# A reordered prologue, with the first two edge chunks made by GpSimd, in a graph-attention layer

### What is the reference?

```python
h = maximum(layernorm(x), 0) @ W            # x: 8192x128, W: 128x128
s1, s2 = h @ a[:128], h @ a[128:]
e = leaky_relu(s1[:, None] + s2[None, :], negative_slope=0.2)
attention = softmax(where(adj > 0, e, -9e15), axis=1)   # adj: 8192x8192 int32, 0 or 1
out = x + elu(attention @ h)
```

### Which lines change?

1. GpSimd makes the edge bytes of chunks 0 and 1 (`first_edges(pool, q)`), after its last normalised group and before its first low part. The semaphore `edge_dve` becomes `edge_made`.
2. GpSimd normalises with four `tensor_scalar` (multiply and add, 128x128 each) a group in place of two `tensor_tensor` of 128x512.
3. `s2_turn` transposes straight from PSUM, and the ScalarE copy `s2_rows` goes behind it.
4. The s1 parts 1 to 3 have places of their own in `s1_turned`, one spread and one copy together, and are turned behind `codes(0, 0)`.
5. ScalarE spreads the weights (`spread_wa`) and makes the row factors (`row_factors`, relu and exp) in place of VectorE's `weights_end` and `constants`. The variance is computed with one operation fewer.
6. VectorE evacuates groups 9 and 10 too, and does the low parts of 0, 9, 11, 13, 14, 15 in place of 0, 2, 4, 14. The orders of ScalarE, VectorE and TensorE are rewritten to match.

```diff
-        DVE_EVACS = (11, 13, 15)
-        LOW_DVE = (0, 2, 4, 14)
+        DVE_EVACS = (9, 10, 11, 13, 15)
+        LOW_DVE = (0, 9, 11, 13, 14, 15)
...
@@ gpsimd
-                pool.tensor_tensor(hn[:, gr % 4, :, :], x_sb[:, gr // GP, :, gr % GP, :], along(7), ALU.mult)\
-                    .then_inc(scaled, 1)
-                pool.wait_ge(scaled, i + 1)
-                pool.tensor_tensor(hn[:, gr % 4, :, :], hn[:, gr % 4, :, :], along(3), ALU.add)\
-                    .then_inc(hn_pool, 1)
+                for g in range(NQ):
+                    b = NQ * gr + g
+                    ins = pool.tensor_scalar(hn[:, gr % 4, g, :], x_sb[:, gr // GP, g, gr % GP, :], ln[:, 7, b:b + 1],
+                                             ln[:, 3, b:b + 1], ALU.mult, ALU.add)
+                ins.then_inc(hn_pool, 1)
...
+            for q in range(2):
+                first_edges(pool, q)
...
@@ scalar
-                act.wait_ge(s2_mm, i + 1)
+                act.wait_ge(s2_turned_parts, i + 1)
...
-            signs(0, 0, (0,))
-            s2_rows(2)
-            s2_rows(3)
-            signs(0, 0, (1, 2))
+            signs(0, 0, (0, 1, 2, 3))
...
-            signs(0, 0, (3,))
+            s2_rows(2)
...
+            s2_rows(3)
             high_parts(0)
...
@@ vector
-                dve.wait_ge(s2_copied, i + 1)
+                dve.wait_ge(s2_mm, i + 1)
...
-                              s2row[:, 512 * i:512 * (i + 1)].rearrange("p (t b k) -> p t k b", b=32, k=NK))\
+                              s2_ps[i % 2][:, :].rearrange("p (t k b) -> p t k b", b=32, k=NK))\
...
-            s2_turn(0)
-            s1_turn(0)
-            evacuate((11,))
-            s1_copy(0)
-            first_edges(0)
-            evacuate((13,))
-            s2_turn(1)
-            evacuate((15,))
-            s2_turn(2)
-            s2_turn(3)
-            s2_largest()
-            s1_turn(1)
-            s2_shifts()
-            first_edges(1)
-            s1_copy(1)
...
+            evacuate((9,))
+            evacuate((10,))
+            s2_turn(0)
+            evacuate((11,))
+            s1_turn(0)
+            weights_largest()
+            evacuate((13,))
+            s2_turn(1)
+            evacuate((15,))
+            s1_copy((0,))
+            bound()
+            s2_turn(2)
+            column_means()
+            s2_turn(3)
+            s2_largest()
+            s2_shifts()
...
+            codes(0, 0)
             dve.wait_ge(bscaled_ready, 1)
             scaled_factors(0)
-            codes(0, 0)
+            masks(0, 0, first=True)
+            s1_turn(1)
+            low(0)
+            scaled_factors(1)
             s1_turn(2)
-            low(0)
-            masks(0, 0, first=True)
-            scaled_factors(1)
-            column_means()
-            s1_copy(2)
+            scaled_factors(2)
             s1_turn(3)
-            scaled_factors(2)
             scaled_factors(3)
-            low(2)
-            s1_copy(3)
+            codes(0, 1)
+            s1_copy((1, 2, 3))
             scaled_factors(4)
-            codes(0, 1)
-            low(4)
             scaled_factors(5)
...
```

More of the change, by code:

```diff
@@ L122, in build @@
         s1col = sb("s1col", [P, NB], f32)
-        small = sb("small", [P, 13], f32)
+        small = sb("small", [P, 20], f32)
         hn_t_high = sb("hn_t_high", [P, G // 2, NK * P], f32)
@@ L156, in build @@
         stats = early[:, NQ * P + 8 * NB:NQ * P + 14 * NB].rearrange("p (b i) -> p b i", i=6)
-        s1_turned = early[:, NQ * P + 14 * NB:NQ * P + 22 * NB].rearrange("p (t a) -> p t a", a=32)
-        later = NQ * P + 22 * NB
+        s1_turned = early[:, NQ * P + 14 * NB:NQ * P + (14 + 8 * XP) * NB].rearrange("p (t a) -> p t a", a=32)
+        later = NQ * P + (14 + 8 * XP) * NB
         w_t, w_sq, colmean_rep, ones = [early[:, later + P * i:later + P * (i + 1)] for i in range(4)]
@@ L287, in by_node, with by_quarter @@
             return bank_[:, :].rearrange("f (g t b) -> f t g b", g=NQ, t=NK)
-        def by_quarter(row, i):
-            return row.rearrange("p (g t) -> p g t", g=NQ)[:, :, NK * XP * i:NK * XP * (i + 1)]
+        def by_quarter(row, parts):
+            return row.rearrange("p (g t) -> p g t", g=NQ)[:, :, NK * XP * parts[0]:NK * XP * (parts[-1] + 1)]
         def pool_groups(gr):
@@ L335, in low_part, with first_edges, edges @@
             return eng.tensor_tensor(lo, uv32[gr % UVR][w], hi, ALU.subtract)
+        def first_edges(eng, q):
+            eng.wait_ge(adj_landed[q], 256)
+            if q >= 2:
+                eng.wait_ge(code_ready, q - 1)
+            eng.tensor_scalar(edge[:, q % 2, :], raw_slot[q].rearrange("p s c -> p (s c)"),
+                              0.0, float(EDGE), ALU.is_gt, ALU.mult).then_inc(edge_made, 1)
+        def edges(eng, n, par):
+            for s2 in range(2):
+                q = 2 * par + s2
+                if isinstance(n, int) and n == 1:
+                    eng.wait_ge(adj_landed[q], 384)
+                else:
+                    eng.wait_ge(adj_landed_pool[q], 128 * n - 128)
+                if s2 == 0:
+                    eng.wait_ge(code_ready, CH * n + 2 * par)
+                eng.tensor_scalar(edge[:, :, 2 * s2 * CC:(2 * s2 + 2) * CC].rearrange("p h (s c) -> p s h c", c=CC),
+                                  raw_rows[q].rearrange("p s (h c) -> p s h c", c=CC),
+                                  0.0, float(EDGE), ALU.is_gt, ALU.mult).then_inc(edge_made, 1)
         @block.sync
@@ L379, in _ @@
                     pool.tensor_copy(sel[:, g, q, :], ident[:, 32 * g:32 * g + 32]).then_inc(ident_ready, 1)
[L382 to L385, removed]
+            for gr in POOL_GROUPS:
                 pool.wait_ge(rstd_ready, gr // GP + 1)
@@ L489, in s2_rows, with spread_wa @@
                                ACT.Copy).then_inc(s2_copied, 1)
+            def spread_wa():
+                act.wait_ge(pe_weights, 3)
+                act.activation(wa_rep[:, :, :], misc_ps[:, 128:130].rearrange("p (i o) -> p i o", o=1)
+                               .to_broadcast([P, 2, 32]), ACT.Copy).then_inc(wa_ready, 1)
             root(0)
[L493 to L504, removed]
+            normalise(0)
+            normalise(1)
+            spread_wa()
+            root(1)
+            evacuate(0)
+            evacuate(1)
+            normalise(4)
+            evacuate(2)
+            normalise(5)
+            evacuate(3)
+            root(2)
+            evacuate(4)
+            normalise(8)
+            evacuate(5)
+            evacuate(6)
+            normalise(9)
+            root(3)
+            evacuate(7)
+            evacuate(8)
+            normalise(12)
+            normalise(13)
+            s2_rows(0)
+            evacuate(12)
+            act.wait_ge(weights_step, 3)
+            act.activation(small[:, 3:4], small[:, 2:3], ACT.Sqrt, scale=float(F)).then_inc(bound_root, 1)
             act.wait_ge(minus_one, 1)
[L506 to L509, removed]
+            act.activation(small[:, 11:12], small[:, 7:8], ACT.Exp)
+            evacuate(14)
+            s2_rows(1)
             act.wait_ge(s1bias_ready, 1)
             act.wait_ge(s2_copied, 2)
-            signs(0, 0, (0,))
-            s2_rows(2)
-            s2_rows(3)
-            signs(0, 0, (1, 2))
+            signs(0, 0, (0, 1, 2, 3))
             def den_highs(h):
@@ L528, in s1_columns, with row_factors @@
                 ins.then_inc(s1col_ready, 1)
+            def row_factors():
+                act.wait_ge(s1col_ready, 1)
+                for i in range(2):
+                    act.activation(zmax[:, i, :], s1col[:, :], ACT.Relu, scale=(2 * i - 1) * (1.0 - ALPHA),
+                                   bias=small[:, 18 + i:19 + i]).then_inc(zmax_ready, 1)
+                act.wait_ge(zmax_ready, 2)
+                act.activation(a_plus[:, :], zmax[:, 0, :], ACT.Exp, scale=-1.0).then_inc(aexp_ready, 1)
+                act.activation(a_minus[:, :], zmax[:, 1, :], ACT.Exp, scale=-1.0).then_inc(aexp_ready, 1)
             def high_parts(gr):
@@ L568, in _ @@
             high_parts(8)
+            row_factors()
             signs(0, 3, (0, 1))
@@ L620, in _ @@
             dve.memset(small[:, 7:8], -1.0).then_inc(minus_one, 1)
-            dve.memset(small[:, 9:10], -1.0).then_inc(minus_one, 1)
-            dve.memset(small[:, 10:11], -ALPHA).then_inc(minus_one, 1)
+            for i, factor in enumerate((-1.0, -ALPHA, ALPHA - 1.0, 1.0 - ALPHA)):
+                dve.memset(small[:, 12 + i:13 + i], factor).then_inc(minus_one, 1)
             step = [0]
@@ L640, in variances @@
                         dve.wait_ge(x_started[g], 16)
-                    for m in range(GP * i, GP * (i + 1)):
-                        ins = dve.bn_stats(stats[:, NQ * m + g, :], x_sb[:, m // GP, g, m % GP, :])
+                    for m in range(GP):
+                        ins = dve.bn_stats(stats[:, NQ * (GP * i + m) + g, :], x_sb[:, i, g, m, :])
                 after(ins)
@@ L646, in variances @@
```

(106 more changed lines are left out.)

79 lines of the change are left out of this document (37 added, 42 removed).

### What does the profiler show before the change?

The page is one execution under the profiler, slowest core; times in us unless marked ns, Lnnn a source line. Parts: engine busy times, 40 slices in busy tenths (PEclk is TensorE's granted clock), DMA queues, the critical chain, the costliest instruction groups (busy, mean ns, idle before and its releaser), DMA issues.

```text
span 990.8 us, 24322 instructions
## 1 busy us (share of the span) xinstructions
PE 955.6 (96%) x8489; PEld 837.6 (85%) x8613; DVE 876.3 (88%) x1187; ACT 640.8 (65%) x814; POOL 729.5 (74%) x1028
## 2 busy tenths in 40 slices
PE   4878999999999999999999999999999999999997
PEld 3467888888888888888888888888888888888886
DVE  7799998899888988898899888988998889889984
ACT  5867677666666776666666776666667766666670
POOL 5359987768787877777887768778877877778800
PEclk9999999999999999999999999999999999999999
DMA  7455688879987888889888779888988988898820
GB/s 250 187 193 213 232 316 321 309 264 329 344 304 254 337 313 311 302 296 330 300 318 296 298 276 347 296 316 292 342 291 295 329 304 290 306 346 298 295 106 16
DMA packets 92605, 281.43 MB, mean 284 GB/s; under 512 B 48432, under 2 KB 56752, under 8 KB 60848
## 3 DMA queue, kind: packets, MB, share of 16 engines
q0 software_dynamic: 76800, 251.84, 69.8%
q1 hardware_dynamic: 15792, 29.44, 8.0%
HBM read 276.89 MB, written 4.19 MB: 284 GB/s over the span
## 4 chain that ended last, share of the span: by engine, by line
PE 90%; DVE 5%; issue 1%; POOL 1%; ACT 1%; DMA 1%; SPq 0%; DVEq 0%
PE acc_plus L1075 45%; PE acc_minus L1076 44%; POOL uv L335 1%; DVE uv L642 1%; PE work L1032 1%; DMA uv<-in_x_dram 1%; DVE hn L887 0%; DVE edge L770 0%; DVE plus L790 0%; DVE code L780 0%; SPq L277 0%; DVE uv L335 0%; PE acc_minus L996 0%; DVE uv L709 0%; ACT uv L534 0%
## 5 line engine op out<-in xcount | busy, mean ns | idle before, releaser
L1075 PE MATMUL acc_plus<-uv,plus 128*128 128x258 f16 x4096 | 905.4, 274 | 8.6 <-POOL uv L335 7.7
L1076 PE MATMUL acc_minus<-uv,minus 128*128 128x258 f16 x4096 | 905.2, 274 | 0.0
L271 POOL DMA_DIRECT2D raw<-in_adj_dram x960 | 664.9, 715 | 173.2 <-DVE edge L770 132.1
L430 ACT ACTIVATE code<-s2row,s_now 128x1024 int8<-128x1024 f32 x480 | 508.7, 1136 | 63.7 <-DVE plus L790 62.7
L1075 PEld LDWEIGHTS acc_plus<-uv,plus 128*128 128x128 fp8e4 x4096 | 401.7, 98 | 58.8 <-POOL uv L335 9.4
L1076 PEld LDWEIGHTS acc_minus<-uv,minus 128*128 128x128 fp8e4 x4096 | 401.7, 98 | 49.0
L770 DVE TENSOR_SCALAR edge<-raw 128x4096 uint8<-128x4096 int32 x124 | 280.4, 2303 | 9.2 <-issue 9.1
L790 DVE STREAM_TRANSPOSE plus<-code 128x1024 uint32<-128x1024 uint32 x128 | 159.4, 1245 | 56.8 <-PE acc_minus L1076 51.9
L780 DVE SCALAR_TENSOR_TENSOR code<-code,edge 128x1024 uint32<-128x1024 uint32 x128 | 157.2, 1228 | 8.0
L460 ACT ACTIVATE hn<-hn 128x256 f32<-128x256 f32 x32 | 13.3, 417 | 206.5 <-DVE hn L834 206.5
L795 DVE TENSOR_SCALAR minus<-plus 128x1024 uint32<-128x1024 uint32 x128 | 89.9, 702 | 4.4
(11 more groups left out here) (117 smaller groups left out, 308.3 us busy)
## 6 DMA issues: line engine op xcount, KB each, us to landing
raw<-in_adj_dram POOLq DMA_DIRECT2D x960, 256.0 KB, 4.6
raw<-in_adj_dram SPq DMA_DIRECT2D x64, 128.0 KB
raw<-in_adj_dram SPq DMA_DIRECT2D x32, 256.0 KB
uv<-in_x_dram SPq DMA_DIRECT2D x16, 256.0 KB, 5.5
hn<-in_x_dram SPq DMA_DIRECT2D x32, 128.0 KB, 3.7
out_dram<-hn SPq DMA_DIRECT2D x32, 128.0 KB, 4.2
w_sb<-in_L_gnn_W_dram SPq DMA_DIRECT2D x1, 64.0 KB, 3.2
a_sb<-in_L_gnn_a_dram SPq DMA_DIRECT2D x2, 0.5 KB, 3.2
```

What stands on the lines that cost most here:

```text
L271: eng.dma_start(raw_rows[q][32 * g:32 * g + 32, s, :], adj_view[g, q // 2, 2 * (q % 2) + s, n, :, :, :]).then_inc(landed, 16)
L430: act.activation(code[:, slot, s * CC:(s + 1) * CC], s2row[:, h * CC:(h + 1) * CC], ACT.Sign, bias=bias).then_inc(signs_ready, 1)
L1075: pe.matmul(acc_plus[par][:, 0:2 * R], plus8[slot][:, gr % NT, k, :], uv[:, j, 0:2 * R], **ends)
L1076: ins = pe.matmul(acc_minus[par][:, 0:2 * R], minus8[slot][:, gr % NT, k, :], uv[:, j, UW:UW + 2 * R], **ends)
```

### How long did it take before?

| | before |
|---|---|
| time, median of 3 | 993.59 us |
| profiled execution | 992.82 us |
| its span | 990.8 us |
| PE busy | 955.6 us (96%) |
| VectorE (DVE) busy | 876.3 us (88%) |
| GpSimd (POOL) busy | 729.5 us (74%) |
| ScalarE (ACT) busy | 640.8 us (65%) |
| PE's share of the chain that ended last | 90% |

### Did it help?

Change in run time: +0.92%.

The changed kernel takes 1001.99 us (median of 4 runs, 1001.7 to 1002.74) against 993.62 us on the same chip: ratio 1.0092, 95% interval 1.0073 to 1.0111. It is slower by 8.4 us; I had forecast 988.0 us.

A forecast was written before the change was run, and what follows sets the result against it. It took VectorE to set the prologue's pace, with TensorE's loop untouched: 5 us from VectorE's chain plus 2 from the s2 chain and shorter front, minus 1.5 for GpSimd and contention, gives 5.5 us, 988.0 us, range 983.5 to 993.5.

The forecast's parts named there:

- an edge pass of 4096 is an estimated 8 us, the two 16 us, so they fill the gap: GpSimd's prologue: at 2 ns an element both edge passes fit the 13.75 us idle before its low parts, ending near 52 us.
- 1 or 2 us: GpSimd in the prologue: expected not to undo the gain but to take 1 or 2 us of it; 1.5 us in the sum.
- VectorE sets the pace: Prologue from about 30 us: VectorE bounds it, busy 9.93 of 10 us from 50 to 60 us.
- The sum of the gain: Prologue: 5 us from VectorE's chain, 2 from the s2 chain and shorter front, minus 1.5 for GpSimd and contention: 5.5 us.
- 4 to 6 us: VectorE's first scaled group in the prologue: estimated to come this much earlier, most of it reaching the first pair's end.
- the s2 chain: Prologue: a ScalarE copy leaves this chain, its wait 2.40 us; with the shorter front counted as 2 us gained.
- The loop did not change: Loop behind the prologue: TensorE's and untouched, so the whole effect is how much earlier pair 1 starts.
- GpSimd ends near 95 us in place of 104.7: GpSimd's low parts in the prologue: 26 in place of 28, at about 1.6 us, end near 95 us instead of 104.7.
- The way to the other side that I named: Integer-to-byte pass takes GpSimd 15 us or more, low parts 13 us late, pair ends 3 to 5 us later: 997 us; slower 0.12.

### Why was the prediction wrong?

The main cause of the outcome: the two edge passes that went to GpSimd take it 13.99 us each, and so the low parts, without which TensorE's first products cannot begin, come late: GpSimd's from 63.70 us in place of 51.09, behind the passes themselves (58.96 us) and behind VectorE multiplies that the passes hold. With the two passes given back to VectorE and all else of the change kept, the kernel took 982.45 us, with low parts from 45.55 us. The passes thus cost 19.5 us (18.6 with each kernel set against the kernel before on its own chip), and the other parts of the change, which gain 10.3 us, could not make up for it.

**The step that failed: "an edge pass of 4096 is an estimated 8 us, the two 16 us, so they fill the gap".** I took the rate of GpSimd's tensor_tensor on fp32, 1.04 us for 512 elements, 2 ns each, for a tensor_scalar from int32 to bytes. That measured 13.99 us for 4096, 3.4 ns an element, against VectorE's 2.28 us. The two passes ran 27.96 us in a gap that was 13.75 us before and 15.0 us with the passes off GpSimd. From this the rest of the step fell too: the passes were to end near 52 us and ended at 58.96 us. No row of the kernel before had GpSimd on this kind of operation, so the range should have reached much further up. The Trainium skill (GPSIMD Engine Reference, 4.1 Engine selection) calls GpSimd's one-input elementwise work roughly line-rate against VectorE; here it was 6.1 times VectorE's time, and the measurement decides.

**"1 or 2 us" for contention with VectorE: too small by far.** While a GpSimd pass ran, VectorE's tensor_scalar operations from SBUF to SBUF with more than one element a partition did not run beside it but ended with it: 9.23 us in place of 0.29 for a 128x128 multiply, 12.37 in place of 0.23 for one of 128x4. Those of one element were not held (0.14 and 0.15 us). The operation that joins edges and signs to codes, with two SBUF inputs, was held too: 12.42 us in place of 1.22 when the multiplies were out of its way. Transposes from PSUM (0.71 us) were not. The Trainium skill (SBUF — State Buffer, Who interferes with whom) states this as an exclusive lock on a port pair that GpSimd shares with VectorE, held for the whole instruction, and names the same kinds of VectorE operation; the rows of the two multiplies agree, ending within 0.1 us of the passes, while the two-input operation ended 1.5 us ahead of the pass's recorded end. What it costs: with the two multiplies made by ScalarE the kernel took 998.04 us, 4.0 us less. The remaining 15.6 of the 19.5 us is not attributed further by that run, since its code operation was still held. There the low parts began 0.8 us behind the end of the passes, once more after a wait for ScalarE, so that run does not tell GpSimd's own lateness from VectorE's. The next two do.

**The holding alone is not the main cause, though the changed kernel's chain of waits runs through it.** Two ways lead from the passes to the first product, and they end close together: GpSimd itself is free at 58.96 us, and VectorE's held multiply ends at 58.99 us, with 4.7 us of exp and scaling behind it until GpSimd can begin. The first product needs a low part of each engine; GpSimd's ended at 65.24 us and VectorE's at 65.80 us. Taking one way off leaves the other. With each pass cut into 16 pieces VectorE's multiplies took 0.45 and 0.23 us and its first scaled group began 11.7 us earlier than in the changed kernel, yet the time was 1001.13 us. GpSimd had become slower (33.77 us for the passes) and its low parts began at 64.42 us. The opposite test: with both passes on VectorE and GpSimd just waiting until 60.96 us before its first low part, the kernel took 997.54 us. Idle or busy, a late GpSimd costs the same.

**"VectorE sets the pace" was true of the kernel before, and did not carry over.** There GpSimd's low parts of the second group waited for ScalarE, and ScalarE for VectorE's scaling. GpSimd in the timeline, then ScalarE's wait from 30 to 130 us (total, times, longest):

```profile
56.40 2.28 POOL L335 TENSOR_TENSOR uv<-hn,uv 128x512 f16<-128x512 f32 x2 [3.77 <-ACT uv L534]
```
```profile
ACT uv L534 <- DVE hn L887: 4.9, 3, 3.8
```

GpSimd had slack then, and I priced its work as if the slack stayed. Once it is late, the others wait for it: TensorE's first product needs the first low part, the s1 matmul stands behind that product, and VectorE's s1 transpose waits for it (15.41 us when GpSimd was made to wait). In all kernels with the changed order the span behind the start of GpSimd's low parts was 935.0 to 937.6 us, while that start moved over 18.9 us. So a start 12.6 us late is to be costed nearly in full, and not at 1 or 2 us.

**The sum of the gain was loose as well.** The terms that I listed for VectorE ahead of the first scaled group are 4.7, 1, 2 and 2.4 us less 1.4 us, some 8.7 us, and I took 4 to 6 us from them without a reason; then I counted the s2 chain once more, within another 2 us. What the changed kernel did there was the reverse: its first scaled group came 11.6 us later (60.30 against 48.69 us).

**What was right.** The loop did not change: TensorE is busy 100.00 us of the 100 from 150 to 250 us in both. The other edits gain: with the passes back on VectorE the kernel took 982.45 us, 10.3 us less than before, and the first scaled group began at 43.14 us, 5.55 us earlier. That this lies within my 4 to 6 us is luck, since 4.7 us of the terms behind that figure were the two passes, which were still in VectorE's way there; I had the other edits too small. I did not split the gain among them. "GpSimd ends near 95 us in place of 104.7" came as 92.0 us there, but as 111.2 us in the changed kernel. The way to the other side that I named, slow passes and low parts 13 us late, is close to what came (13.99 us a pass, low parts 12.6 us late). But I gave it 3 to 5 us and 997 us, since I let the prologue recover most of that delay; the end of the prologue moved by 9.26 us.

### What carries over to other kernels?

An idle gap on GpSimd is worth filling only with an operation whose duration on GpSimd is known for that kind and those types; here a rate from another kind was off by 1.7 times. When the operation overruns the gap, what waits for GpSimd is late with it: here nearly one for one. While a long GpSimd operation runs, look at what VectorE does in that stretch: here a multiply of four elements lasted 12.37 us of a pass of 13.99 us. And before moving work off the busiest engine, ask what the first product waits for: here it came to wait for the engine with the gap.

### What did the runs show of the hardware?

- GpSimd's tensor_scalar from int32 to uint8 took 13.99 us for 4096 elements a partition and 1.06 us for 256. Between the two that is 3.37 ns an element and 0.2 us for each operation. Its tensor_scalar on fp32 took 0.45 us for 128 elements. Whether the types or the compare make the difference was not tried.
- Beside a GpSimd pass that read SBUF, VectorE's multiplies of 128x128, 128x4 and 128x2 from SBUF to SBUF and its operation with two SBUF inputs were held; multiplies of 128x1 (0.14 and 0.15 us) and transposes from PSUM (0.71 us) were not. With the pass in pieces of 1.06 us the two multiplies took 0.45 and 0.23 us, so neither waited for a whole piece.
- A held VectorE operation ended with GpSimd's in both cases of the changed kernel (45.09 with 44.99, 58.99 with 58.96 us), but the held code operation of the run with multiplies on ScalarE ended at 56.93 us, 1.5 us ahead of the recorded end of the pass (58.43). In the kernel before with the passes on GpSimd it was 1.5 us too (62.65 and 64.16 us). Spans on GpSimd are rough in the profile, and this stays open.
- After the change TensorE was busy 4.54 and 4.62 us in the two stretches from 40 to 60 us, and its granted clock from 60 to 70 us was 0.50, the 1.2 GHz level; its first products there took 0.42 us each in place of the 0.27 us of the kernel before. With the passes back on VectorE the clock was 1.00 in the stretches from 40 to 70 us. With GpSimd merely waiting TensorE was idle from 50 to 60 us at 0.50, and yet its span behind the first low part was no longer (935.0 us against 935.3). So no cost of the clock shows there, but no run separates it.
